# Message pass of a graph network: segment sum ahead of the counts on TensorE, the window add behind the joins on VectorE

## The chip, the cores and the metric

The kernel runs on one core of a Trainium2 chip. The metric is the time of one execution on the device, in microseconds (us). TensorE (PE) multiplies matrices, VectorE (DVE), ScalarE (ACT) and GpSimd (POOL) work on tiles in on-chip memory, SyncE (SP) only issues transfers. Each engine runs its own instructions in order, and engines wait for each other by counting semaphores.

## The reference

A graph has 12500 nodes and 412500 edges, sorted by destination. A message network and then two graph convolutions run over it. The change touches the first only:

```python
msg_in = jnp.concatenate([x[row], edge_attr], axis=-1)
h = msg_in @ W1 + b1
h = jax.nn.gelu(_layernorm(h, g1, be1), approximate=False)
msg = h @ W2 + b2
agg = jax.ops.segment_sum(msg, col, num_segments=x.shape[0])
u = jnp.concatenate([x, agg], axis=-1) @ Wu + bu
u = jax.nn.gelu(_layernorm(u, gu, beu), approximate=False)
```

The convolutions need, for each pair of a source and a destination block, how many edges lie between them (`segment_sum` of `h[src] * norm` over the same graph). The kernel makes these counts during the message pass and stores them in DRAM.

## The kernel before, in words

The edges are cut into 404 groups of 1024 (eight tiles of 128 edges, four chunks of two tiles). The message pass does one group a step; four steps (k = 0 to 3) make a ring, and every buffer of a group has four copies. Each engine's loop body is one ring long, ScalarE's is two rings long.

What happens to group s, and in which step:

- Step s - 2 and later, GpSimd: eight gathers of rows from the node table into `msg_rows` (L545). A buffer is free when the group four before it has been scaled.
- Step s, TensorE: the edge part, `edge_attr @ W1e`, for chunks 0 and 1, later 2 and 3 (L562, two buffers of two tiles). VectorE: four joins, gathered row + edge part (L638), row products and their sum for the variance (L644 to L656).
- Step s + 1 or s + 2: for two groups at once, the reciprocal root by three Newton rounds (L662 to L686), in even steps.
- Step s + 2: VectorE scales chunks 0 and 1 (L701) and shifts chunks 2 and 3 (L711), which ScalarE multiplies (L834); ScalarE does the four gelus (L843). VectorE also writes the one-hot tile of the destinations (`place`, L692).
- Steps s + 3 and s + 4, TensorE: the segment sum, four parts of two matmuls (L574), chunks 0 and 1 late in step s + 3, chunks 2 and 3 in step s + 4. VectorE then adds the sum to a window of 64 accumulator rows (`add`, L453), ScalarE stores that window in DRAM (L440), and only when the store has landed does it load the window of the next group (L447).

Beside this the counts are made. Once a step VectorE marks block codes (L736, six or four instructions) and in even steps source rows (L723), at the end of the step. In the next step TensorE makes nine counts (six if k = 0) of two matmuls each from the marks (L590) in two buffers, and ScalarE evicts each (L854). The first count waits for the marks, the third and each later one for the eviction two before it. After 33 counts SyncE stores the ring's 3 MB in DRAM (L511): it waits for the sixth eviction of the next step k = 0.

What sets the order is the order in which the code is written: `step` on TensorE (L595 to L617), `even_step` and `odd_step` on VectorE (L740 to L791), `step` on ScalarE (L858 to L879). `segment_sum(s - 4, k, ...)` stands for the group of four steps ago, `count_part(a, b)` for counts a to b - 1 of the step, `evict_part(a, b)` for their evictions. The edge part of chunk 2 waits for join 0, that of chunk 3 for join 1 (L558).

Of the kernel before, what the change touches and what calls it, by code (L numbers as in the profile page):

```python
# [460 lines left out]
def message_pass(nc, sh, a, m):  # L461

    with ExitStack() as ctx:
# [87 lines left out]
        def _(pe):  # L551
# [43 lines left out]
            def step(s, i, k):  # L595
                def count_part(first, last):
                    if k >= 1:
                        count(i, k - 1, first, last)
                    elif not isinstance(s, int):
                        count(i - 1, RING - 1, first, last)  # L600

                edge_part(s, i, k, (0, 1))
                count_part(0, 2)
                if not isinstance(s, int):
                    segment_sum(s - 4, k, (2, ))
                count_part(2, 4)
                if not isinstance(s, int):
                    segment_sum(s - 4, k, (3, ))
                count_part(4, 5)
                edge_part(s, i, k, (2, 3))  # L610
                count_part(5, 7)
                if not isinstance(s, int) or s >= 3:
                    segment_sum(s - 3, (k - 3) % RING, (0, ))
                count_part(7, 8)
                if not isinstance(s, int) or s >= 3:
                    segment_sum(s - 3, (k - 3) % RING, (1, ))
                count_part(8, 9)  # L617

            pe.sem_inc(summed, RING)
            ring_steps(pe, sh.G, step)  # L620
# [6 lines left out]
        def _(dve):  # L627
# [18 lines left out]
            def var_dot(s):  # L646
                dve.wait_ge(stat, s * 3 + 1)
                nc.vector.tensor_reduce(dot[:, 0, :], prod[:, :, :], AX.X, ALU.add).then_inc(stat, 1)
# [28 lines left out]
            def root_times(pair, r):  # L677
                dve.wait_ge(newton, pair * NEWTON + (3 + 3 * r))
                nc.vector.tensor_tensor(work[:, :, :], work[:, :, :], half[:, :, :], ALU.mult).then_inc(newton, 1)
# [60 lines left out]
            def even_step(s, i, k):  # L740
# [2 lines left out]
                root_shift(pair)  # L743
                join(s, i, k, 1)
                root_guess(pair)
                if not isinstance(s, int):
                    add(dve, s - 4, k)
                root_square(pair, 0)
                place(s - 2, (k - 2) % RING)
                root_times(pair, 0)  # L750
# [3 lines left out]
                root_square(pair, 1)  # L754
                var_products(s, i, k)
                root_times(pair, 1)
                var_dot(s)
                root_step(pair, 1)
                var_row(s, k)
# [11 lines left out]
            def odd_step(s, i, k):  # L771
                pair = i * 2 + k // 2 - 1
                kl = (k - 2) % RING
                join(s, i, k, 0)
                scale(s - 2, kl, pair, 0)
                join(s, i, k, 1)
                scale(s - 2, kl, pair, 1)
                if not isinstance(s, int):
                    add(dve, s - 4, k)
                place(s - 2, (k - 2) % RING)  # L780
                scale(s - 2, kl, pair, 2)
                join(s, i, k, 2)
                scale(s - 2, kl, pair, 3)
                join(s, i, k, 3)
                var_products(s, i, k)
                shift(s - 2, kl, 2)
                var_dot(s)
                shift(s - 2, kl, 3)
                var_row(s, k)
                var_eps(s, k)  # L790
                mark_codes(i, k)  # L791
# [36 lines left out]
        def _(act):  # L828
# [29 lines left out]
            def step(s, i, k, h, at):  # L858
# [5 lines left out]
                    elif not isinstance(s, int):  # L864
                        evict(i - 1, RING - 1, 1 - h, at if h else at - 1, first, last)

                evict_part(0, 2)
                if k % 2 and (not isinstance(s, int) or s >= 2):
                    multiply(s - 2, (k - 2) % RING, pair)
                evict_part(2, 5)  # L870
                if not isinstance(s, int):
                    store(act, s - 4, k)
                evict_part(5, 9)
                if k % 2 == 0 and (not isinstance(s, int) or s >= 2):
                    multiply(s - 2, (k - 2) % RING, pair)
                if not isinstance(s, int) or s >= 3:
# [1052 lines left out]
```

## Time and profile before

| | |
|---|---|
| median of three runs | 9806.88 us (9797.01 to 9808.05) |
| the profiled execution | 9805.07 us |
| its span | 9803.3 us |
| busy share: TensorE, VectorE, GpSimd, ScalarE | 77%, 58%, 56%, 35% |
| mean granted TensorE clock | 0.892 of full speed |
| message pass | from about 284 us to about 5782 us (first window load, last window store) |

The page cuts the span in 40 slices of 245 us. In slices 2 to 23 VectorE stands at 8 tenths, TensorE at 7, ScalarE at 5, GpSimd at 5: that is the message pass. Behind it TensorE is at 9 and VectorE at 1: the convolutions. A number in brackets behind a row is idle time of that engine just ahead of it, and who ended it. `x4` in a row of the timeline is a merged row of four instructions. Time in a row of the timeline counts from the start of the span.

### The profile page before, as it was taken

What the parts mean: (1) busy time and instruction counts of PE and PEld (TensorE: products, weight loads), DVE (VectorE), ACT (ScalarE), POOL (GpSimd) and SP (SyncE); (2) the same over time, 40 slices, a digit from 0 to 9 for tenths busy, and PEclk for the clock granted to TensorE, in tenths of its full rate; (3) what the DMA queues carried; (4) which work ended last, traced back from release to release, by engine and by line L of the source; (5) the groups of instructions that cost most, each with busy time, mean ns of one, the idle gap of its engine ahead of it and who ended that gap; (6) DMA issues with size and microseconds to landing.
All of it is one profiled execution on the core that took longest, in us unless ns stands there. A gap on an engine that the chain in (4) does not pass through costs nothing. (4 is left out here: it accounts for less than half of the span.)

```text
span 9803.3 us, 178473 instructions
## 1 busy us (share of the span) xinstructions
PE 7510.0 (77%) x42663; PEld 3458.9 (35%) x42663; DVE 5688.4 (58%) x15055; ACT 3402.2 (35%) x7109; POOL 5499.4 (56%) x5563
## 2 busy tenths in 40 slices
PE   4777777777777777777777774999999579999982
PEld 3222222222222222222222253444444244444441
DVE  5888888888888888888888866111111131111114
ACT  2555555555555555555555534000000020000002
POOL 0655555555555555555555521766666247666650
PEclk8888888888888888888888887999999789999995
DMA  5555555555555556555655554877777568777883
GB/s 196 182 185 178 184 179 181 181 181 182 178 185 177 186 175 187 175 188 175 187 175 188 175 166 162 256 249 247 245 244 244 135 215 257 250 248 248 252 218 100
DMA packets 1011073, 1939.60 MB, mean 198 GB/s; under 512 B 242422, under 2 KB 843759, under 8 KB 996592
## 3 DMA queue, kind: packets, MB, share of 16 engines
q1 hardware_dynamic: 621334, 1090.82, 33.0%
q0 software_dynamic: 266496, 757.95, 28.0%
q10 hardware_dynamic: 122560, 83.43, 2.9%
q8 instruction: 221, 3.62, 0.2%
q14 instruction: 462, 3.78, 0.1%
HBM read 1535.57 MB, written 396.02 MB: 197 GB/s over the span
## 5 line engine op out<-in xcount | busy, mean ns | idle before, releaser
L545 POOL DMA_INDIRECT msg_rows<-table,msg_idx x3232 | 3279.2, 1015 | 2216.7 <-DVE msg_hid L711 913.7
L1071 PE MATMUL conv_ps_dense<-conv_adj,split 128*128 128x484 bf16 x14112 | 3028.0, 374 | 180.4 <-DMA conv_adj<-counts 85.9
L1036 POOL DMA_INDIRECT conv_rows<-conv_table,conv_idx x2304 | 2201.7, 956 | 1569.9 <-issue 739.9
L590 PE MATMUL msg_ps_count<-msg_code_marks,msg_row_marks 128*128 128x363 bf16 x6666 | 1667.4, 365 | 1518.4 <-DVE msg_code_marks L736 1371.4
L854 ACT ACTIVATE msg_counts<-msg_ps_count 128x363 bf16<-128x363 f32 x3333 | 1596.8, 504 | 1900.3 <-PE msg_ps_count L590 1774.7
L574 PE MATMUL msg_ps_sum<-msg_hid,msg_onehot 128*64 128x257 f32 x6464 | 1976.9, 437 | 14.4 <-ACT msg_hid L843 14.4
L1071 PEld LDWEIGHTS conv_ps_dense<-conv_adj,split 128*128 128x128 bf16 x14112 | 1352.4, 97 | 1729.2 <-issue 179.1
L1094 DVE TENSOR_TENSOR cols<-cols,conv_ps_dense 128x11 f32 x2112 | 353.2, 167 | 1940.4 <-DVE cols L1094 1294.3
L590 PEld LDWEIGHTS msg_ps_count<-msg_code_marks,msg_row_marks 128*128 128x128 bf16 x6666 | 504.7, 106 | 2732.7 <-issue 1820.4
L1670 ACT ACTIVATE cols<-cols,colc 128x896 f32<-128x896 f32 x28 | 29.1, 1041 | 3551.4 <-DVE cols L1677 3551.2
L638 DVE TENSOR_TENSOR msg_rows<-msg_rows,msg_ps_e 128x576 f32<-128x576 f32 x1616 | 1204.7, 746 | 40.8 <-PE msg_ps_e L562 25.7
L574 PEld LDWEIGHTS msg_ps_sum<-msg_hid,msg_onehot 128*64 128x64 f32 x6464 | 856.3, 153 | 931.8 <-issue 663.0
L843 ACT ACTIVATE msg_hid<-msg_hid 128x512 f32<-128x512 f32 x1616 | 883.8, 618 | 282.2 <-DVE msg_hid L711 210.4
L736 DVE TENSOR_SCALAR msg_code_marks<-ramp,code 128x1089 bf16<-128x1089 f16 x2222 | 968.9, 506 | 8.6
L834 ACT ACTIVATE msg_hid<-msg_rows,msg_rstd 128x256 f32<-128x256 f32 x1616 | 682.8, 496 | 229.9 <-DVE msg_rstd L686 213.0
L701 DVE SCALAR_TENSOR_TENSOR msg_hid<-msg_rows,msg_rstd,msg_ps_const 128x256 f32<-128x256 f32 x1616 | 717.6, 476 | 7.1
L562 PE MATMUL msg_ps_e<-wm,msg_ea_t 32*128 32x288 f32 x6464 | 627.3, 455 | 55.9 <-DMA msg_ea_n<-in_ea_n 47.0
L453 DVE TENSOR_TENSOR msg_window<-msg_window,msg_ps_sum 64x257 f32<-64x257 f32 x404 | 170.3, 421 | 853.5 <-PE msg_ps_sum L574 838.1
L711 DVE TENSOR_TENSOR msg_hid<-msg_hid,msg_ps_const 128x512 f32<-128x512 f32 x808 | 539.7, 679 | 1.1 <-ACT msg_hid L834 0.4
L1094 DVE TENSOR_TENSOR cols<-cols,conv_ps_near 128x64 f32 x288 | 63.9, 222 | 778.7 <-PE conv_ps_near L1058 638.6
L562 PEld LDWEIGHTS msg_ps_e<-wm,msg_ea_t 32*128 32x128 f32 x6464 | 255.7, 184 | 312.0 <-issue 260.3
L723 DVE TENSOR_TENSOR msg_row_marks<-msg_ps_const,row_of 128x1536 bf16<-128x1536 f32 x202 | 326.8, 1618 | 0.0
(212 smaller groups left out, 3408.8 us busy)
## 6 DMA issues: line engine op xcount, KB each, us to landing
conv_adj<-counts SPq DMA_DIRECT2D x1344, 423.5 KB
counts<-msg_counts SPq DMA_DIRECT2D x101, 2964.5 KB, 9.7
msg_ea_t<-in_ea_t SPq DMA_DIRECT2D x404, 128.0 KB
msg_ea_n<-in_ea_n SPq DMA_DIRECT2D x404, 128.0 KB
msg_rows<-table,msg_idx POOLq DMA_INDIRECT x3232, 3.0
conv_rows<-conv_table,conv_idx POOLq DMA_INDIRECT x2304
msg_window<-acc ACTq DMA_DIRECT2D x404, 64.2 KB
acc<-msg_window ACTq DMA_DIRECT2D x404, 64.2 KB
```

The costliest lines, as they stand in the source:

```text
L545: nc.gpsimd.indirect_dma_start(rows[:, k, t, :], None, m["table"], bass.IndirectOffsetOnAxis(idx[:, k * TG + t:k * TG + t + 1], axis=0)).t ...
L562: last = nc.tensor.matmul(ps_e[:, c % 2, j, 0:TV], ea_t[r, k, t // QK, :], m["wm"][r, :], start=True, stop=True)
L574: ins = nc.tensor.matmul(ps_sum[k % 2], onehot[:, k, t, :], hid[:, k, t, :], start=(t == 0), stop=(t == TG - 1))
L590: ins = nc.tensor.matmul(ps_count[:, n % 2, 0:MW], row_marks[:, 2 * p + j, :], code_marks[:, p - PAIRS_OF[k][0], j, c * MW:(c + 1) * MW], ...
L638: nc.vector.tensor_tensor(r, r, ps_e[:, c % 2, :, 0:TV], ALU.add).then_inc(joined, 1)
L701: ins = nc.vector.scalar_tensor_tensor(out=hid[:, k, t, 0:H], in0=rows[:, k, t, 0:H], scalar=rstd[:, k % 2, t:t + 1], in1=be1, op0=ALU.mul ...
L736: nc.vector.tensor_scalar(code_marks[:, n, j, :], m["ramp"][:, :], m["code"][:, bass.ds(i * CT + (2 * p + j), 1)], None, ALU.is_equal).the ...
L834: ins = nc.scalar.activation(hid[:, k, t, 0:H], rows[:, k, t, 0:H], ACT.Identity, scale=rstd[:, k % 2, t:t + 1])
L843: nc.scalar.activation(h, h, ACT.Gelu).then_inc(activated, 1)
L854: nc.scalar.activation(counts[:, h, c * BANK_B:(c + 1) * BANK_B, p * SLOTS:(p + 1) * SLOTS], ps_count[:, n % 2, 0:MW].rearrange("p (b s) - ...
L1036: nc.gpsimd.indirect_dma_start(rows[:, r, t, :], None, m["conv_table"][layer], bass.IndirectOffsetOnAxis(idx[:, r * TG + t:r * TG + t + 1] ...
L1071: last = nc.tensor.matmul(ps_dense[k][:, 0:dense], m["split"][:, c * CH_B + b, q * D:(q + 1) * D], adj[:, n % A_RING, :, :, b * SW:(b + 1) ...
```

## The change

TensorE, in each step: the segment sum of chunks 2 and 3 of group s - 4 moves ahead of all counts, right behind the edge part of chunks 0 and 1. Three counts (they were five) then stand ahead of the edge part of chunks 2 and 3; the others are spread 2, 2, 2. VectorE: in odd steps the window add moves from behind the second scaling to behind the row products, in even steps from behind join 1 to behind the second half product of the root. `var_dot` and the first shift swap places in odd steps. ScalarE: evictions go by 3, 3, 3 instead of 2, 3, 4, so that multiply (odd steps) and store stand one eviction later.

```diff
--- before.py
+++ after.py
@@ -600,21 +600,17 @@
                         count(i - 1, RING - 1, first, last)
 
                 edge_part(s, i, k, (0, 1))
-                count_part(0, 2)
                 if not isinstance(s, int):
-                    segment_sum(s - 4, k, (2, ))
-                count_part(2, 4)
-                if not isinstance(s, int):
-                    segment_sum(s - 4, k, (3, ))
-                count_part(4, 5)
+                    segment_sum(s - 4, k, (2, 3))
+                count_part(0, 3)
                 edge_part(s, i, k, (2, 3))
+                count_part(3, 5)
+                if not isinstance(s, int) or s >= 3:
+                    segment_sum(s - 3, (k - 3) % RING, (0, ))
                 count_part(5, 7)
                 if not isinstance(s, int) or s >= 3:
-                    segment_sum(s - 3, (k - 3) % RING, (0, ))
-                count_part(7, 8)
-                if not isinstance(s, int) or s >= 3:
                     segment_sum(s - 3, (k - 3) % RING, (1, ))
-                count_part(8, 9)
+                count_part(7, 9)
 
             pe.sem_inc(summed, RING)
             ring_steps(pe, sh.G, step)
@@ -743,8 +739,6 @@
                 root_shift(pair)
                 join(s, i, k, 1)
                 root_guess(pair)
-                if not isinstance(s, int):
-                    add(dve, s - 4, k)
                 root_square(pair, 0)
                 place(s - 2, (k - 2) % RING)
                 root_times(pair, 0)
@@ -754,6 +748,8 @@
                 root_square(pair, 1)
                 var_products(s, i, k)
                 root_times(pair, 1)
+                if not isinstance(s, int):
+                    add(dve, s - 4, k)
                 var_dot(s)
                 root_step(pair, 1)
                 var_row(s, k)
@@ -775,16 +771,16 @@
                 scale(s - 2, kl, pair, 0)
                 join(s, i, k, 1)
                 scale(s - 2, kl, pair, 1)
-                if not isinstance(s, int):
-                    add(dve, s - 4, k)
                 place(s - 2, (k - 2) % RING)
                 scale(s - 2, kl, pair, 2)
                 join(s, i, k, 2)
                 scale(s - 2, kl, pair, 3)
                 join(s, i, k, 3)
                 var_products(s, i, k)
+                if not isinstance(s, int):
+                    add(dve, s - 4, k)
+                var_dot(s)
                 shift(s - 2, kl, 2)
-                var_dot(s)
                 shift(s - 2, kl, 3)
                 var_row(s, k)
                 var_eps(s, k)
@@ -864,13 +860,13 @@
                     elif not isinstance(s, int):
                         evict(i - 1, RING - 1, 1 - h, at if h else at - 1, first, last)
 
-                evict_part(0, 2)
+                evict_part(0, 3)
                 if k % 2 and (not isinstance(s, int) or s >= 2):
                     multiply(s - 2, (k - 2) % RING, pair)
-                evict_part(2, 5)
+                evict_part(3, 6)
                 if not isinstance(s, int):
                     store(act, s - 4, k)
-                evict_part(5, 9)
+                evict_part(6, 9)
                 if k % 2 == 0 and (not isinstance(s, int) or s >= 2):
                     multiply(s - 2, (k - 2) % RING, pair)
                 if not isinstance(s, int) or s >= 3:
```

TensorE in step k = 1, from its first instruction; L562 is the edge part, L590 counts, L574 the segment sum. Before:

```order
L79 ISA
L562 MATMUL msg_ps_e<-wm,msg_ea_t 128x288 x4
L584 ISA
L79 REGISTER_ALU
L590 MATMUL msg_ps_count<-msg_code_marks,msg_row_marks 128x363 x4
L572 REGISTER_ALU
L574 MATMUL msg_ps_sum<-msg_hid,msg_onehot 64x257 x2
L588 REGISTER_ALU
L590 MATMUL msg_ps_count<-msg_code_marks,msg_row_marks 128x363 x2
L584 REGISTER_ALU
L588 REGISTER_ALU
L590 MATMUL msg_ps_count<-msg_code_marks,msg_row_marks 128x363 x2
```

After:

```order
L79 ISA
L562 MATMUL msg_ps_e<-wm,msg_ea_t 128x288 x4
L572 REGISTER_ALU
L574 MATMUL msg_ps_sum<-msg_hid,msg_onehot 64x257 x2
L572 REGISTER_ALU
L574 MATMUL msg_ps_sum<-msg_hid,msg_onehot 64x257 x2
L584 ISA
L79 REGISTER_ALU
L590 MATMUL msg_ps_count<-msg_code_marks,msg_row_marks 128x363 x4
L588 REGISTER_ALU
L590 MATMUL msg_ps_count<-msg_code_marks,msg_row_marks 128x363 x2
L79 REGISTER_ALU
```

The four matmuls of L574 now stand ahead of the wait for marks (L584 ISA); the third count follows the first two directly.

VectorE in step k = 1, an odd one; L638 and L634 are joins, L453 the window add, L692 the one-hot tile, L701 a scaling. Before, from join 1 on:

```order
L638 TENSOR_TENSOR msg_rows<-msg_rows,msg_ps_e 128x2x288
L701 SCALAR_TENSOR_TENSOR msg_hid<-msg_rows,msg_rstd,msg_ps_const 128x256
L451 REGISTER_ALU
L452 ISA
L453 TENSOR_TENSOR msg_window<-msg_window,msg_ps_sum 64x257
L692 ISA
L692 TENSOR_TENSOR msg_onehot<-msg_ps_const,place 128x512
L701 SCALAR_TENSOR_TENSOR msg_hid<-msg_rows,msg_rstd,msg_ps_const 128x256
```

After, from join 3 on (L640 row products, L644 their sum, L707 a shift):

```order
L634 TENSOR_TENSOR msg_rows<-msg_rows,msg_ps_e 128x2x288
L640 TENSOR_TENSOR msg_prod<-msg_rows,msg_ea_n 128x256
L451 REGISTER_ALU
L452 ISA
L453 TENSOR_TENSOR msg_window<-msg_window,msg_ps_sum 64x257
L643 ISA
L644 TENSOR_REDUCE msg_dot<-msg_prod 128x8
L705 ISA
L707 TENSOR_TENSOR msg_hid<-msg_hid,msg_ps_const 128x2x256
L705 REGISTER_ALU
```

The add now stands behind four joins, the one-hot tile and the row products.

ScalarE in step k = 0 of the first half of its loop body, which has six evictions (L854, now L850); L439 and L440 are the store of the window, L834 and L830 the multiplies. Before, from the fifth eviction on:

```order
L854 ACTIVATE msg_counts<-msg_ps_count 128x33x11
L437 ISA
L439 ISA
L439 TENSOR_LOAD low
L439 ISA x2
L440 ISA
L440 DMA acc<-msg_window 64x257
L853 REGISTER_ALU
L854 ACTIVATE msg_counts<-msg_ps_count 128x33x11
L831 ISA
L832 REGISTER_ALU
L834 ACTIVATE msg_hid<-msg_rows,msg_rstd 128x256 x4
```

After, from the sixth eviction on:

```order
L850 ACTIVATE msg_counts<-msg_ps_count 128x33x11
L437 ISA
L439 ISA
L439 TENSOR_LOAD low
L439 ISA x2
L440 ISA
L440 DMA acc<-msg_window 64x257
L827 ISA
L828 REGISTER_ALU
L830 ACTIVATE msg_hid<-msg_rows,msg_rstd 128x256 x4
```

The store was ahead of the sixth eviction and now stands behind it.

## Rows read from the trace of the kernel before

**Rows 1.** Waits, 1000 to 5000 us: engine, line, releaser; total us, times, longest

```profile
DVE msg_window L453 <- PE msg_ps_sum L574: 606.3, 292, 3.2
```

**Rows 2.** Busy time from 1000 to 5000 us: PE, PEld, DVE, ACT, POOL, clock, DMA

```profile
1000.00:5000.00 4000.00, 2895.21 (x14187) 1168.30 (x14179) 3317.54 (x8199) 2254.95 (x4761) 2377.69 (x2343) 0.87 0.59 182
```

**Rows 3.** Timeline of VectorE over a ring: start us, us, engine, line

```profile
3001.25 0.74 DVE L638 TENSOR_TENSOR msg_rows<-msg_rows,msg_ps_e 128x576 f32<-128x576 f32 x1
...
3006.11 0.43 DVE L453 TENSOR_TENSOR msg_window<-msg_window,msg_ps_sum 64x257 f32<-64x257 f32 x1 [2.68 <-PE msg_ps_sum L574]
...
3009.47 0.50 DVE L644 TENSOR_TENSOR msg_prod<-msg_rows,msg_ea_n 128x256 f32<-128x256 f32 x1
...
3013.49 0.75 DVE L638 TENSOR_TENSOR msg_rows<-msg_rows,msg_ps_e 128x576 f32<-128x576 f32 x1
...
3018.33 0.41 DVE L453 TENSOR_TENSOR msg_window<-msg_window,msg_ps_sum 64x257 f32<-64x257 f32 x1 [3.19 <-PE msg_ps_sum L574]
...
3019.98 0.75 DVE L638 TENSOR_TENSOR msg_rows<-msg_rows,msg_ps_e 128x576 f32<-128x576 f32 x1 [0.48 <-PE msg_ps_e L562]
...
3030.25 0.75 DVE L638 TENSOR_TENSOR msg_rows<-msg_rows,msg_ps_e 128x576 f32<-128x576 f32 x1
...
3034.34 0.43 DVE L453 TENSOR_TENSOR msg_window<-msg_window,msg_ps_sum 64x257 f32<-64x257 f32 x1 [1.89 <-PE msg_ps_sum L574]
...
3042.54 0.74 DVE L638 TENSOR_TENSOR msg_rows<-msg_rows,msg_ps_e 128x576 f32<-128x576 f32 x1
...
3045.10 0.42 DVE L453 TENSOR_TENSOR msg_window<-msg_window,msg_ps_sum 64x257 f32<-64x257 f32 x1 [0.82 <-PE msg_ps_sum L574]
...
3046.20 0.74 DVE L638 TENSOR_TENSOR msg_rows<-msg_rows,msg_ps_e 128x576 f32<-128x576 f32 x1
...
3049.55 1.66 DVE L701 SCALAR_TENSOR_TENSOR msg_hid<-msg_rows,msg_rstd,msg_ps_const 128x256 f32<-128x256 f32 x4
3051.12 1.38 DVE L711 TENSOR_TENSOR msg_hid<-msg_hid,msg_ps_const 128x512 f32<-128x512 f32 x2
...
3056.46 0.74 DVE L638 TENSOR_TENSOR msg_rows<-msg_rows,msg_ps_e 128x576 f32<-128x576 f32 x1
```

**Rows 4.** Timeline of ScalarE over the same ring

```profile
3001.62 1.69 ACT L834 ACTIVATE msg_hid<-msg_rows,msg_rstd 128x256 f32<-128x256 f32 x4
...
3015.74 0.89 ACT L854 ACTIVATE msg_counts<-msg_ps_count 128x363 bf16<-128x363 f32 x2 [1.32 <-issue]
...
3018.20 0.89 ACT L854 ACTIVATE msg_counts<-msg_ps_count 128x363 bf16<-128x363 f32 x2 [1.57 <-issue]
...
3035.56 0.52 ACTq L440 DMA_DIRECT2D acc<-msg_window  x1
...
3040.45 2.19 ACT L843 ACTIVATE msg_hid<-msg_hid 128x512 f32<-128x512 f32 x4 [1.02 <-DVE msg_hid L711]
...
3042.55 0.86 ACT L854 ACTIVATE msg_counts<-msg_ps_count 128x363 bf16<-128x363 f32 x2
```

**Rows 5.** Timeline of TensorE, edge part of chunks 2 and 3, k = 0

```profile
3019.18 0.77 PE L562 MATMUL msg_ps_e<-wm,msg_ea_t 32*128 32x288 f32 x8
```

**Rows 6.** Timeline, sixth eviction of k = 0 and SyncE's store of counts

```profile
3020.89 0.51 ACT L854 ACTIVATE msg_counts<-msg_ps_count 128x363 bf16<-128x363 f32 x1 [1.09 <-PE msg_ps_count L590]
...
3021.63 0.35 SPq L511 DMA_DIRECT2D counts<-msg_counts  x1
```

**Rows 7.** Timeline behind the loop, stores (L440) and loads (L447) of windows

```profile
5748.54 0.35 SPq L511 DMA_DIRECT2D counts<-msg_counts  x1
...
5752.57 0.51 ACTq L440 DMA_DIRECT2D acc<-msg_window  x1
...
5758.57 0.52 ACTq L447 DMA_DIRECT2D msg_window<-acc  x1
...
5775.55 0.51 ACTq L440 DMA_DIRECT2D acc<-msg_window  x1
...
5778.31 0.51 ACTq L447 DMA_DIRECT2D msg_window<-acc  x1
```

## The prediction

> **What bounds the kernel now.** I read the totals of waits first, then the busy time of the engines over the same 4000 us, then the order of instructions of one ring (four steps, k = 3, 0, 1, 2). Between 1000 and 5000 us VectorE is busy 3317.5 us, ahead of TensorE (2895), GpSimd (2378) and ScalarE (2255) [rows 2]. Of the 682 us that VectorE isn't busy, 606.3 are one wait, that of the window add for the segment sum, 292 times [rows 1]. So a step lasts 4000 / 292.5 = 13.67 us and a ring 54.7 us, and the message pass is some 100 such rings (404 steps). The other half of the program, the convolution, isn't touched.
>
> In the ring shown, the first joins of the steps stand at 3001.25 (k = 3), 3013.49 (k = 0), 3030.25 (k = 1), 3042.54 (k = 2) and 3056.46. VectorE waits 2.68 us in k = 3, 3.19 and 0.48 in k = 0, 1.89 in k = 1 and 0.82 in k = 2 [rows 3]. Without these waits the steps take 12.24 - 2.68 = 9.56, 16.76 - 3.67 = 13.09, 12.29 - 1.89 = 10.40 and 13.92 - 0.82 = 13.10 us: a ring of 46.15. The cause of the wait is plain in the order: the segment sum of chunks 2 and 3, whose data is old, stands behind the first counts, which need the marks that VectorE makes last in the step before.
>
> **What the change removes.** TensorE now does both chunks of that sum ahead of the first count, in the time in which it waited for marks, and VectorE adds three joins later. Both take the 606 us away. If nothing else came in, a ring would fall from 54.7 to about 46.4 (busy 45.3, plus the 76 us of other idle time over 73 rings). What is late next is not on VectorE.
>
> **What it adds on ScalarE, odd steps.** ScalarE's store waits for the add, and all its work behind the store is in order: three evictions of counts, the load of the next window, the four gelus, then the first eviction of the next step. I count from an odd step's first join. The product ends at 9.97 - 1.25 - 2.68 (wait) - 0.46 (old place of the add) = 5.58 after it [rows 3], so the add ends at 6.0. Store: 0.79 after an add's end (3034.77 to 3035.56), so 6.8, and 0.6 to issue [rows 3, 4]. Three evictions: two take 0.86, the third waits for its count and takes 0.5 more, about 1.6 with that, so 9.0. Load and its issue: 1.02 between eviction and gelu, so 10.0; gelus 2.19 [rows 4]. The load also waits until the store has landed; in a quiet stretch the load follows a store by 2.76 us [rows 7], 0.15 more than the above. So the gelus end at 12.4. Before, they ended at 3042.64, which is 12.39 after that step's first join. ScalarE's part of an odd step isn't shortened at all, while VectorE leaves the step after 9.56 or 10.40 us: 2.84 or 2.0 us of ScalarE's work stick out into the even step.
>
> There the third count stands ahead of the edge part of chunks 2 and 3, and it needs the first eviction. From the end of the gelus to join 2: 0.42 until the first eviction is over (3042.55 + 0.51 - 3042.64), a count at 0.45 (estimated from the 0.86 of two evictions, which two counts feed), 0.80 from edge part to join (3019.18 to 3019.98): 1.67 us [rows 3 to 5]. VectorE wants join 2 at 46.20 - 42.54 - 0.82 - 0.42 = 2.42 [rows 3]. In k = 0 it gets it at 2.84 + 1.67 = 4.51, a wait of 2.1; in k = 2 at 3.67, a wait of 1.2. This cost doesn't stand in the profile of before (its nearest row is the 0.48 us of 3019.98); its bounds are 0, if gelus come earlier than I lay them, and 3.3, all of the 1.67 and more, if the store lands later amid gathers. I take the laid-out values.
>
> **Even steps, the multiplies.** In k = 2 the add ends two joins of 0.75 and a product of some 0.45 behind join 2, and lasts 0.42: 3.67 + 1.95 + 0.42 = 6.0. Store 6.8, three evictions end at 9.0, and only then come the four multiplies, 1.69 in all [rows 4], so that chunk 2 is there at 9.9 and chunk 3 at 10.7. VectorE's own scaling starts 49.55 - 46.20 + 0.42 = 3.8 after join 2 and lasts 1.66 [rows 3], to 9.1; its shift of chunk 3 (0.68 each) would start at 9.8 and starts at 10.7: 1.0 us more. In k = 0 only six counts are due, all ahead of the store, so the multiplies end at 10.0 and nothing waits; in half the rings, though, ScalarE stands 1.32 and 1.57 us for nothing that the profile names, as at 3015.74 and 3018.20 in the shown k = 0 [rows 4]. That step is the first of ScalarE's loop body, which is two rings long, so I charge 2.6 us in one ring of two, 1.3 a ring; before, part of it was hidden in the waits.
>
> **The counts write.** In k = 0 the store now stands behind the sixth eviction. SyncE sends the 3 MB of counts 0.23 us after that eviction (3021.63 behind 3020.89 + 0.51) [rows 6]; the store waits for the add and reads its address, so it will be issued during that write. Before, it stood one eviction ahead of it. The one store in the trace that was issued inside such a write is at the pass's end: the write at 5748.54, the store at 5752.57, and the load that waits for it only at 5758.57, 6.0 us after the store and 10.03 after the write [rows 7]. Taking 6.0 after the store (7.7 + 6.0 = 13.7), the gelus of k = 0 end at 16.5, 1.4 us into k = 1, and join 2 there (wanted at about 3.1) comes 0 to 1 us late; I charge 0.6. Its bounds are 0 and 4, the latter from the 10.03 us (below).
>
> The Trainium skill ("DMA: Bandwidth & Descriptors", section "Queues, rings and completion order") says that each DMA engine takes turns between its queues by whole packets. By that rule the price belongs to the store's own few packets and not to the rest of the write, and the sum stays as I have it, with 6.0 us; the trace has a single case and can't tell.
>
> **The sum.** Ring: 9.56 + 10.40 + (13.09 + 2.1 + 1.3) + (13.10 + 1.2 + 1.0) + 0.6 = 52.4 us. Against 54.7 that is 2.3 us a ring, 230 us in 100 rings. The profiled execution took 9805 us (its span 9803.3), as good as the median 9806.9, so the forecast is 9575 us.
>
> Other edits at nothing: GpSimd's gathers are busy 2378 / 292.5 = 8.1 us a step out of 13.1, and their buffers are freed by the scaling, whose place among the joins stays. The adds wait neither for the sum (done a step end earlier) nor for their window, loaded one step ahead. TensorE's work a step is 2895 / 292.5 = 9.9 us at a mean granted clock of 0.87, under the step; its cover is the 2 to 3 us left idle ahead of the marks, and if the clock fell for longer, counts would be late for the evictions.
>
> **The rivals.** (a) The forecast, ScalarE's order as the new tie, 9575. (b) VectorE is bound by itself: for it speaks that no other engine is busy over 59% of the stretch outside TensorE; against it the chain above. Ring 46.4, 8.3 x 100 = 830 off: 8975. (c) The chain is there but shorter: ScalarE's gaps of k = 0 hidden and no wait for multiplies. Ring 52.4 - 1.3 - 1.0 - 0.6 = 49.5: 9285. (d) Slower: the store of k = 0 isn't landed before the whole counts write. The write goes out at about 7.4, the load at 17.4, the gelus end at 20.2, that is 5.05 into k = 1 (k = 0 lasts 15.2); join 2 comes at 6.7 to 7.4 where 3.1 is wanted, a wait of about 3.9 in place of my 0.6. Ring 55.7, 1.0 us over before: 9905. It decides if the load stands more than about 8.4 us behind the store, since then the 2.3 us are used up. For it speaks that the one load behind such a write stood 6.0 us where the quiet one stood 2.76; against it, that the store went out 4 us into the write there, so that both readings fit. (e) All waits move and the ring stays: 9805.
>
> The Trainium skill has the rule that would bring (d) about: the same section says that a semaphore's increment lands only after every earlier write of that DMA engine, across its queues. By that the store, issued right behind the big write, is seen late, and the time would be the 9905 us.
>
> **How the numbers follow.** (a) 47%, (b) 6%, (c) 17%, (d) 25%, (e) 5%. The range reaches from (c) to just past (d), 9290 to 9920; the forecast's own is 9450 to 9700. A measurement here tells 0.2% (20 us, 0.2 us a ring) from no change. Faster 0.70, same 0.05, slower 0.25.
>
> **What would show it.** The wait of the window add for the segment sum: gone. VectorE's join waiting for the edge part: from next to nothing to 2 us in even steps. Its shift waiting for the multiplies in k = 2: about 1 us. ScalarE's load issued 2.8 us after the store in k = 1, 2, 3 and 6 us (or 10 after the counts write) in k = 0, and the join wait of k = 1 next to it. The forecast is wrong if the joins don't wait for the edge part, or if k = 1 waits for more than 2 us.

## The result, and the profile after

| | before | after |
|---|---|---|
| median of three runs | 9806.88 us | 10634.01 us (10612.3 to 10644.0) |
| ratio to before | 1 | 1.0843 (1.0814 to 1.0871) |
| span of the profiled execution | 9803.3 us | 10632.2 us |
| mean granted TensorE clock | 0.892 | 0.846 |

The change makes the kernel 8.4% slower. The forecast was 9575 us, 2.4% faster, and its range ended at 9920.

The wait that the change was to remove is gone: the row of the window add [rows 1] has no successor in the list of waits. Two others of VectorE stand there. The waits of the kernel after, 1000 to 5000 us (engine, line, releaser: total us, times, longest):

```profile
ACT msg_hid L839 <- issue: 913.3, 219, 10.6
...
DVE msg_rows L634 <- PE msg_ps_e L562: 822.3, 253, 7.4
...
DVE msg_hid L707 <- ACT msg_hid L830: 159.5, 101, 2.3
```

VectorE's joins now wait 822 us for the edge part, and its shifts 160 us for ScalarE's multiplies, together more than the 606 us of before. The first line is ScalarE standing ahead of its gelus; "issue" means that no instruction in the profile explains it. In the timeline below the load of the window, which waits for the store, stands in that gap. The same stretch by engine (PE, PEld, DVE, ACT, POOL busy with counts; clock, DMA share, GB/s), to be held against [rows 2]:

```profile
1000.00:5000.00 4000.00, 2717.91 (x12351) 1099.96 (x12350) 2941.19 (x7130) 1942.41 (x4137) 2060.02 (x2039) 0.80 0.51 157
```

In the same 4000 us 2039 gathers were made and not 2343: a step takes 4000 / 254.9 = 15.7 us (13.67 before), a ring 62.8. Every engine is less busy, and TensorE's clock is lower, 0.80 for 0.87: nobody has become the bound, everybody waits.

Where this is in the ring is seen by averaging the steps of 1000 to 3000 us of the timeline, 36 rings before and 32 after (us; the forecast's laid-out values in brackets):

| step | length before | length after | join waits for edge part | shift waits for multiplies |
|---|---|---|---|---|
| k = 0 | 15.7 | 18.0 (16.5) | 4.2 (2.1, and 1.3 from gaps) | 0.8 (0) |
| k = 1 | 12.8 | 17.2 (11.0) | 6.3 (0.6) | 0 |
| k = 2 | 14.1 | 17.2 (15.3) | 2.4 (1.2) | 1.7 (1.0) |
| k = 3 | 12.1 | 10.4 (9.6) | 0 | 0 |

The largest gap between forecast and chip is in k = 1. The timeline of the kernel after, from a step k = 0 into k = 1, all engines (start us, us, engine, line):

```profile
2990.43 0.35 SPq L511 DMA_DIRECT2D counts<-msg_counts  x1
...
2990.87 0.51 ACTq L440 DMA_DIRECT2D acc<-msg_window  x1
2991.59 1.70 ACT L830 ACTIVATE msg_hid<-msg_rows,msg_rstd 128x256 f32<-128x256 f32 x4 [1.30 <-DVE msg_rstd L682]
...
3001.58 0.51 ACTq L447 DMA_DIRECT2D msg_window<-acc  x1
3002.20 2.19 ACT L839 ACTIVATE msg_hid<-msg_hid 128x512 f32<-128x512 f32 x4 [8.90 <-issue]
3004.30 0.86 ACT L850 ACTIVATE msg_counts<-msg_ps_count 128x363 bf16<-128x363 f32 x2
...
3004.83 0.79 PE L590 MATMUL msg_ps_count<-msg_code_marks,msg_row_marks 128*128 128x363 bf16 x2 [6.69 <-ACT msg_counts L850]
3005.55 1.34 PE L562 MATMUL msg_ps_e<-wm,msg_ea_t 32*128 32x288 f32 x8
...
3006.93 0.75 DVE L634 TENSOR_TENSOR msg_rows<-msg_rows,msg_ps_e 128x576 f32<-128x576 f32 x1 [5.57 <-PE msg_ps_e L562]
```

Read from top to bottom this is one chain. The counts write goes out at 2990.43, the window store 0.44 us behind it. ScalarE does its multiplies, then stands 8.9 us; its load goes out at 3001.58, 10.7 us behind the store and 11.15 behind the write. Gelus, first eviction, third count (TensorE had waited 6.69 us for that eviction), edge part, and then VectorE's join, which waited 5.57 us. Over the rings from 1000 to 3000 us the load stands 10.7 to 12.4 us behind the store in k = 0 (mean 11.5), and 3.3 to 4.0 us in the mean of each other step (single ones 2.8 to 4.6). In the kernel before, the store of k = 0 was issued 1.3 to 1.4 us ahead of the write and the load came 4.8 to 5.0 us behind it, without a wait.

```profile
q1 hardware_dynamic: 80, 1.90, 93.8%
...
q1 hardware_dynamic: 16, 0.38, 290.1%
q10 hardware_dynamic: 16, 0.02, 13.8%
...
q1 hardware_dynamic: 16, 0.38, 198.3%
q10 hardware_dynamic: 16, 0.02, 9.9%
```

(A packet counts whole where it starts, so a short stretch can show over 100%.) For 4.8 us behind its issue the store moves nothing: 80 rows of the write go first. Then 16 rows of the store and 16 of the write start side by side, and again about 1 us later, and once more at 2997.70 to 2998.25. The last 16 rows of the store start from 2999.45 on, as the write's last rows end, and the load goes out 1.4 us behind the last packet. So the store was let in, but one short row for one long row, and a long row takes about 1 us. That it ends with the write lies in the numbers here: four to five of eight long rows ahead of it, the others between its own four. In the 32 rings its first row starts 4.3 to 5.2 us behind its issue, its last packet ends 1.15 to 1.6 us ahead of the load.

### The profile page after: what moved, and what is told of

The parts are those of the page before. It is cut to its first block and busy times, and to the rows that moved or that the text cites. A ratio compares the mean times of both kernels' runs of the same rounds, so it can differ in the third digit from the quotient of the medians.

```text
span 10632.2 us, 178473 instructions
## 1 busy us (share of the span) xinstructions
PE 7814.5 (73%) x42663; PEld 3592.8 (34%) x42663; DVE 5777.9 (54%) x15055; ACT 3376.1 (32%) x7109; POOL 5484.2 (52%) x5563
## 5 line engine op out<-in xcount | busy, mean ns | idle before, releaser
L590 PE MATMUL msg_ps_count<-msg_code_marks,msg_row_marks 128*128 128x363 bf16 x6666 | 1744.7, 380 | 1973.6 <-ACT msg_counts L850 1383.9
L850 ACT ACTIVATE msg_counts<-msg_ps_count 128x363 bf16<-128x363 f32 x3333 | 1584.8, 502 | 1662.4 <-PE msg_ps_count L590 1306.1
L634 DVE TENSOR_TENSOR msg_rows<-msg_rows,msg_ps_e 128x576 f32<-128x576 f32 x1616 | 1205.9, 746 | 1323.0 <-PE msg_ps_e L562 1306.9
L574 PE MATMUL msg_ps_sum<-msg_hid,msg_onehot 128*64 128x257 f32 x6464 | 1890.3, 430 | 15.1 <-ACT msg_hid L839 15.1
L590 PEld LDWEIGHTS msg_ps_count<-msg_code_marks,msg_row_marks 128*128 128x128 bf16 x6666 | 523.9, 107 | 3251.1 <-ACT msg_counts L850 1879.4
L574 PEld LDWEIGHTS msg_ps_sum<-msg_hid,msg_onehot 128*64 128x64 f32 x6464 | 867.7, 151 | 924.4 <-issue 643.9
L732 DVE TENSOR_SCALAR msg_code_marks<-ramp,code 128x1089 bf16<-128x1089 f16 x2222 | 993.2, 514 | 7.8
L562 PE MATMUL msg_ps_e<-wm,msg_ea_t 32*128 32x288 f32 x6464 | 883.2, 554 | 128.2 <-DVE msg_rows L634 70.2
L830 ACT ACTIVATE msg_hid<-msg_rows,msg_rstd 128x256 f32<-128x256 f32 x1616 | 682.8, 496 | 143.0 <-issue 80.8
L707 DVE TENSOR_TENSOR msg_hid<-msg_hid,msg_ps_const 128x512 f32<-128x512 f32 x808 | 533.3, 686 | 264.8 <-ACT msg_hid L830 242.1
L562 PEld LDWEIGHTS msg_ps_e<-wm,msg_ea_t 32*128 32x128 f32 x6464 | 353.8, 221 | 499.7 <-issue 285.9
L688 DVE TENSOR_TENSOR msg_onehot<-msg_ps_const,place 128x512 f32<-128x512 f32 x404 | 276.9, 685 | 4.7
```

The costliest lines, as they stand in the source:

```text
L562: last = nc.tensor.matmul(ps_e[:, c % 2, j, 0:TV], ea_t[r, k, t // QK, :], m["wm"][r, :], start=True, stop=True)
L574: ins = nc.tensor.matmul(ps_sum[k % 2], onehot[:, k, t, :], hid[:, k, t, :], start=(t == 0), stop=(t == TG - 1))
L590: ins = nc.tensor.matmul(ps_count[:, n % 2, 0:MW], row_marks[:, 2 * p + j, :], code_marks[:, p - PAIRS_OF[k][0], j, c * MW:(c + 1) * MW], ...
L634: nc.vector.tensor_tensor(r, r, ps_e[:, c % 2, :, 0:TV], ALU.add).then_inc(joined, 1)
L732: nc.vector.tensor_scalar(code_marks[:, n, j, :], m["ramp"][:, :], m["code"][:, bass.ds(i * CT + (2 * p + j), 1)], None, ALU.is_equal).the ...
L830: ins = nc.scalar.activation(hid[:, k, t, 0:H], rows[:, k, t, 0:H], ACT.Identity, scale=rstd[:, k % 2, t:t + 1])
```

## The experiments

All medians are of four runs (the write in 7 pieces: two); each ratio is to the kernel before, run beside it on the same chip, with its 95% interval. "Ring" is the mean distance between two counts writes from 1000 to 3000 us.

**The counts write held back.** The changed kernel, in which SyncE stores the counts only when the window store of that step has landed:

```diff
                 sp.wait_ge(evicted, done * (3 * SUB))
+                sp.wait_ge(win_sems[1], done * (RING * 16) - (RING - 1) * 16)
```

> The changed kernel, but SyncE also waits, before it stores the ring's counts, until the window store of the same step k = 0 has landed. Theory A (in k = 0 the window store is issued 0.3 us behind the 3 MB counts write and is seen to land only when that write has, 11.4 us later; the load, the gelus and the first eviction of k = 1 wait for it): store to load in k = 0 falls from 11.4 to about 4 us, the join wait of k = 1 from 6.35 to under 1 us, the ring from 62.8 to about 56.5, the time from 10634 to about 10000 us. The rest over the kernel before is the other stores' landing (3.3 to 4.1 us where I reckoned 2.76). Theory B (the counts write plays no part; ScalarE's order, 3-3-3 evictions and a late add, makes the 8%): store to load may fall but the time stays within 1% of 10634 us. Possible side cost: the window load now goes out beside the counts write, so the add of k = 1 could wait up to 2 us for its window.

Measured: 10002 us, ratio 1.0217 (1.0199 to 1.0234). Ring 56.7; store to load in k = 0 falls to 2.9 us, the other steps keep 3.1 to 4.0 in the mean; the join wait of k = 1 is gone (k = 1 lasts 11.1 us, the add in it waits 0.5 us for its window). The waits of this run:

```profile
DVE msg_rows L635 <- PE msg_ps_e L563: 489.0, 212, 5.1
```

Theory A holds, with its size. The 8% are two things: some 6% from one transfer behind another, and some 2% that stay. TensorE's clock is no rival for the 6%: the granted clock from 1000 to 5000 us is 0.81 here and 0.80 in the changed kernel.

**The kernel before with that store alone moved.** ScalarE's store in k = 0 one eviction later, nothing else:

```diff
-                evict_part(2, 5)
+                at_store = 5 if k else 6
+                evict_part(2, at_store)
                 if not isinstance(s, int):
                     store(act, s - 4, k)
-                evict_part(5, 9)
+                evict_part(at_store, 9)
```

> The kernel before with one thing of the change alone: in steps k = 0 ScalarE's window store stands behind the sixth eviction (the one that releases the counts write) instead of behind the fifth. Theory A: store to load in k = 0 goes from 4.9 to about 11.5 us, the gelus of k = 0 end 8 us later, at about 6 us into k = 1, the second half of k = 1's segment sum waits for it, some 4.5 us a ring, time about 10260 us. Theory B: one eviction's place costs nothing, 9807 us within 0.3%.

Measured: 10149 us, ratio 1.0364 (1.0347 to 1.0381), 3.6 us a ring. Its timeline from k = 0 into k = 1:

```profile
3027.68 0.35 SPq L511 DMA_DIRECT2D counts<-msg_counts  x1
...
3027.80 0.50 ACTq L440 DMA_DIRECT2D acc<-msg_window  x1
...
3039.21 0.51 ACTq L447 DMA_DIRECT2D msg_window<-acc  x1
```

The store is issued 0.12 us behind the write and the load 11.4 us behind the store (11.1 in the mean). One eviction's place costs 3.6% in a kernel that is otherwise untouched; it costs less there than in the changed kernel because there only the add of k = 1 waits longer (6.6 us, 2.4 before). I had expected 4.5 us a ring and 10260 us.

**Only that place put right in the changed kernel.**

```diff
-                evict_part(3, 6)
+                at_store = 6 if k else 5
+                evict_part(3, at_store)
                 if not isinstance(s, int):
                     store(act, s - 4, k)
-                evict_part(6, 9)
+                evict_part(at_store, 9)
```

> The changed kernel with one store moved: in steps k = 0 ScalarE's window store stands behind the fifth eviction, ahead of the sixth that releases the counts write; all other places stay (evictions 3, 3, 3). Theory A: the whole 11 us landing is a matter of this one place; the join wait of k = 1 goes, the join waits of k = 0 and k = 2 stay; about 9980 us, near the run with the write held back (10002 us). What then stays to ScalarE's order put back in full (9746 us) is the price of one eviction more ahead of the store and the multiplies in the other steps. Rival: the place in k = 0 alone gives 9746 us, and the other evictions' places cost nothing.

Measured: 9839 us, ratio 1.0055 (1.0038 to 1.0071), ring 54.9. The store of k = 0 goes out 1.3 to 2.0 us ahead of the write, and the load 3.3 us behind the store in the mean. I had expected 9980. Holding the write back costs more, 1.8 us a ring; 0.5 of it is the add's wait for its window in k = 1, the rest wasn't separated. 1.0843 / 1.0055 = 1.078: of the 8.4%, 7.8% are this one order of two transfers. The joins still wait:

```profile
DVE msg_rows L634 <- PE msg_ps_e L562: 476.4, 216, 4.8
```

**ScalarE's whole order put back.** Evictions 2, 3, 4 as before, TensorE and VectorE as changed.

```diff
-                evict_part(0, 3)
+                evict_part(0, 2)
...
-                evict_part(3, 6)
+                evict_part(2, 5)
...
-                evict_part(6, 9)
+                evict_part(5, 9)
```

> The changed kernel with ScalarE's order alone put back (evictions 2, 3, 4; the store behind the fifth, so ahead of the counts write). Theory A: in k = 0 the store is issued some 0.5 to 1 us ahead of the counts write and is seen after about 4 us instead of 11.4; the join wait of k = 1 (6.35 us) goes, as it did with the write held back (10002 us). Time about 9950 us, still slower than before, since the add stays late and ScalarE's tail of odd steps still sticks into the even ones (3 to 4 us join wait in k = 0 and k = 2). Theory B (late add alone costs nothing, the evictions' place did it all): under 9550 us, the time of TensorE's part alone.

Measured: 9746 us, ratio 0.9935 (0.9918 to 0.9952), ring 53.9. I had expected 9950; it lies between my two theories. ScalarE's eviction ahead of multiply and store costs 1.2% in the steps other than k = 0 (1.0055 to 0.9935); join waits 390.6 us instead of 476.4. In k = 0 the two runs have the same order. What is left over TensorE's part alone (0.9935 to 0.9754) is VectorE's part, the late add.

**TensorE's part alone.** The segment sum ahead of the counts and the edge part behind the third count; VectorE and ScalarE as before.

> The kernel before with TensorE's part of the change alone: segment sum of chunks 2 and 3 ahead of the counts, three counts ahead of the edge part; VectorE's add and ScalarE's store stay where they were, so the store stays ahead of the counts write. Theory A: the add no longer waits (606 us in 4000 gone), the store goes out early, the gelus of odd steps end 1 to 2 us into the even step, joins wait 1 to 2 us twice a ring: ring about 50, time about 9350 us, faster than before. Theory B (moving the segment sum or the edge part behind the third count is what hurts): 9900 us or more.

Measured: 9546 us, ratio 0.9754 (0.9738 to 0.9770), ring 52.1. Waits of VectorE in this run:

```profile
DVE msg_window L453 <- DMA msg_window<-acc: 244.6, 193, 2.8
DVE msg_rows L634 <- PE msg_ps_e L562: 150.7, 140, 3.5
...
DVE msg_hid L707 <- ACT msg_hid L830: 46.8, 97, 1.0
```

The add waits no more for the sum, as theory A says, but for the load of its window, which I had not listed. The gain is 245 us, of the 830 us of rival (b) that the removed wait alone would give, and also less than the 440 us that I had expected.

**VectorE's part alone.** The add behind the row products, TensorE and ScalarE as before.

```diff
                 root_guess(pair)
-                if not isinstance(s, int):
-                    add(dve, s - 4, k)
                 root_square(pair, 0)
...
                 root_times(pair, 1)
+                if not isinstance(s, int):
+                    add(dve, s - 4, k)
                 var_dot(s)
...
```

The cut shows the even step; the odd one is as in the change.

> The kernel before with VectorE's part of the change alone (the window add behind the row products). The add was reached 4.5 to 5.5 us into an odd step because the sum came late; wanted at 5.6 it should find the sum ready, so most of the 8.3 us a ring of add waits goes without any change on TensorE. But the store goes out later, and the joins of even steps hang on the second segment sum and on ScalarE's evictions ahead of the edge part: theory A, join waits of 1.5 to 3 us in k = 0 and k = 2, time 9650 to 9800 us. Rival: VectorE's part alone gives as much as TensorE's alone (9546 us).

Measured: 10991 us, ratio 1.1228 (1.1210 to 1.1247), ring 66.6. The add waits no more for the sum, but the times of both theories fall. The waits of ScalarE in this run, and the timeline of an odd step:

```profile
ACT msg_counts L854 <- issue: 1063.4, 272, 4.8
...
3003.31 0.43 DVE L453 TENSOR_TENSOR msg_window<-msg_window,msg_ps_sum 64x257 f32<-64x257 f32 x1
...
3004.54 0.51 ACTq L440 DMA_DIRECT2D acc<-msg_window  x1
3005.18 0.89 ACT L854 ACTIVATE msg_counts<-msg_ps_count 128x363 bf16<-128x363 f32 x2 [4.50 <-issue]
```

ScalarE stands about 4 us in each step ahead of its store, 1063 us in 4000 (69 before): the store waits for the add, and four of its nine evictions stand behind. TensorE's counts wait for these evictions and its next edge part for the counts; VectorE's joins wait 7.0 us in k = 0, 3.7 in k = 2 and 1.9 in the odd steps. The store is ahead of the write here in k = 0 and the load comes 3.2 to 3.7 us behind it, so the write has no part in this loss. That I had expected 9650 to 9800 here is the same mistake as in the forecast, in another place: I asked what the add waits for, and not who waits behind the one who waits for the add.

**The edge part ahead of the third count, with the write held back.** Against the run with the write held:

```diff
-                count_part(0, 3)
+                count_part(0, 2)
                 edge_part(s, i, k, (2, 3))
-                count_part(3, 5)
+                count_part(2, 5)
```

> The changed kernel with the counts write held back (10002 us) and with the edge part of chunks 2 and 3 ahead of the third count instead of behind it, so that join 2 no longer hangs on ScalarE's first eviction. Theory A (the join waits of k = 0 and k = 2, 3.85 and 3.04 us, are the path gelu, first eviction, third count, edge part): these waits go to under 0.5 us. ScalarE itself is then late with the multiplies, so the shift waits of k = 0 and 2 (0.8 and 1.3 us) grow by 1 to 3 us; net 3 to 4 us a ring, about 9650 us. Rival: ScalarE's order is the tie wherever it is read, the wait only moves to the multiplies, time within 1% of 10000 us.

Measured: 10008 us, ratio 1.0208 (1.0191 to 1.0225); without this edit 1.0217. The waits:

```profile
DVE msg_hid L708 <- ACT msg_hid L831: 433.9, 142, 6.2
DVE msg_rows L635 <- PE msg_ps_e L563: 147.7, 189, 1.5
DVE msg_window L453 <- DMA msg_window<-acc: 63.6, 69, 2.4
```

The join waits fall from 489 to 148 us, and the shift waits rise from 148 to 434. The rival holds: ScalarE's order is the tie wherever it is read, and taking the first place where VectorE reads it only moves the wait to the next.

**The counts write in 7 pieces.** The changed kernel, the write issued as 7 writes of a seventh of each row.

> The changed kernel with the counts write issued as 7 writes of one seventh each (rows of 3.4 KB instead of 23.7 KB, same bytes). If the DMA engines take turns between the queues by packets and the store's own few packets each wait for one long packet of the write, the store to load time in k = 0 falls from 11.4 to about 5 us and the time to about 10050 us. If the store's signal comes only when all of the write before it is through, it stays at about 11 us and the time at about 10630 us.

Measured: 9942 us, ratio 1.0156 (1.0134 to 1.0178). Its timeline in k = 0 (the first row is seven issues):

```profile
3023.83 6.25 SPq L514 DMA_DIRECT2D counts<-msg_counts  x7
...
3024.25 0.51 ACTq L441 DMA_DIRECT2D acc<-msg_window  x1
...
3029.72 0.51 ACTq L448 DMA_DIRECT2D msg_window<-acc  x1
```

The load stands 5.5 us behind the store here, 5.1 in the mean, instead of 10.7 to 12.4. Packets by queue from 3023.83 to 3026.10, and from 3026.10 to 3027.70:

```profile
q1 hardware_dynamic: 186, 0.58, 64.3%
...
q1 hardware_dynamic: 157, 0.48, 81.5%
q10 hardware_dynamic: 80, 0.07, 19.3%
```

All 80 packets of the store are through when 1.1 of the write's 3.0 MB have started. A row of the write takes 0.14 us now instead of 1, and the store's turns take 1.2 us from the first to the last instead of 5.1 (means): that is the row length, and the first reading of the expectation holds. The first row of the store starts 1.9 us behind its issue instead of 4.6 (mean); here the row length counts too, but SyncE also takes 6.25 us to issue the seven, so less of the write stands ahead, and these two weren't separated.

**Four tries at a faster kernel.** All have TensorE's new order with the edge part ahead of the third count. The first has nothing else:

> TensorE's part alone (9546 us) with the edge part of chunks 2 and 3 ahead of the third count. The join waits of k = 0 (1.83 us) and k = 2 (0.23) go, the waits of the add for its window load (1.46, 1.28, 0.45 us) stay or grow: ring from 52.1 to about 50.3, time about 9370 us. Rival: what the joins gain the add loses to its window load, which hangs on the store before: time within 0.3% of 9546 us.

Measured: 9677 us, ratio 0.9870 (0.9853 to 0.9886), slower than TensorE's part alone (0.9754). The add, now reached sooner, waits 280.0 us for its window load and the shifts 166.9 us for the multiplies. It is what the rival said in kind, and 1.2% worse, as the shifts wait too (46.8 us before this edit).

The second has the add one join later (behind join 2):

> As the one before (TensorE's part, edge part ahead of the third count), with VectorE's window add one join later than in the kernel before: behind join 2, not behind join 3 and the row products. If the add's wait for its window load (3.2 us a ring) is only a matter of 1.2 us of time, half or more of it goes: ring 48.5 to 49.5, time about 9230 us. Rival: the later add makes the store and all of ScalarE behind it later by the same time, and the loss comes back as join or shift waits: no faster than the kernel without it.

Measured: 9544 us, ratio 0.9733 (0.9717 to 0.9750). The waits:

```profile
DVE msg_hid L707 <- ACT msg_hid L830: 204.9, 116, 3.8
DVE msg_rows L634 <- PE msg_ps_e L562: 139.3, 192, 1.6
DVE msg_window L453 <- DMA msg_window<-acc: 49.7, 43, 1.8
```

The wait for the window load falls from 280 to 50 us, and half of the gain comes back as join and shift waits. With TensorE's part alone it is the fastest version here; the two intervals overlap.

The third has the add at its old place and, on ScalarE, the store behind the third eviction and the load ahead of the last two; the fourth adds the write in pieces:

```diff
-                evict_part(2, 5)
+                evict_part(2, 3)
                 if not isinstance(s, int):
                     store(act, s - 4, k)
-                evict_part(5, 9)
+                evict_part(3, 7)
+                if not isinstance(s, int) or s >= 3:
+                    load(act, s - 3, k + 1)
+                evict_part(7, 9)
```

> TensorE's part with the edge part ahead of the third count (9677 us), and on ScalarE the store one or two evictions earlier (behind the third) and the load ahead of the last two evictions instead of behind them. The add's waits for its window load (1.49, 1.78, 0.49 us a ring, 280 us in 4000) go; the load no longer stands between the last eviction and the gelus, where it waited for the store's landing. Ring 53.3 to about 49, time about 9280 us. Rival: ScalarE's total work sets the ring, so the waits come back as shift waits: within 1% of 9677 us.

> As the one before, with the counts write in 7 pieces. In k = 0 the load goes out beside the write; with one long packet per row it would land late. If that still costs in k = 1 after the earlier load, this is 50 to 150 us faster than the kernel without it; if the load has enough time, the same within 0.3%.

Measured: 9625 us, ratio 0.9833 (0.9816 to 0.9849), and 9613 us, 0.9823 (0.9806 to 0.9839). The wait for the window load falls from 280.0 to 44.1 us, but the shift waits rise from 166.9 to 313.2. The rival is right: ring and time hardly move (0.4%). With the load out of the way early, the pieces give nothing that can be measured.

The parts side by side:

| TensorE | VectorE | ScalarE | ratio |
|---|---|---|---|
| old | old | old | 1 |
| new | old | old | 0.975 |
| old | new | old | 1.123 |
| new | new | old | 0.994 |
| new | new | new, store of k = 0 ahead of the write | 1.006 |
| old | old | old, store of k = 0 behind the write | 1.036 |
| new | new | new (the change) | 1.084 |

## Why the prediction was wrong, point by point

**What bounds the kernel, and what the change removes.** Right: the add's wait for the sum [rows 1] is gone in all runs with TensorE's new order (at most 20 us of it are left). But I gave the removal to both parts together. TensorE's part alone does it and gains 2.5%; VectorE's part gains nothing and costs 2% on top of it (0.9754 to 0.9935).

**The counts write: the step that failed.** I charged 0.6 us a ring, from a load 6.0 us behind its store [rows 7]. Measured in k = 0: 10.7 to 12.4 us, and a join wait of 6.3 us in k = 1. The one store of the trace before had been issued 4 us into its write, and its 6.0 us fit two readings: a fixed price behind the store, or the end of the write. I took the first as the likelier, and gave the second, rival (d), 25%. The prediction says that the trace can't tell. It could, by the packets. From 5748.54 to 5756.50, and from 5756.50 to 5757.20, in the kernel before:

```profile
q1 hardware_dynamic: 128, 3.04, 90.4%
...
q10 hardware_dynamic: 80, 0.07, 31.5%
q1 hardware_dynamic: 16, 0.00, 1.1%
```

The store of 5752.57 didn't start a packet until all 128 rows of the write had: 64 of them, four for each DMA engine, went behind its issue. So the 6.0 us were no price of the store's own: they were the write's rows, four for each engine, that were ahead of it. Four rows ahead, and one more for each further row of the store, come near all eight of the write, which is rival (d). The runs show it: a store issued 0.1 to 0.4 us behind the write is waited for until 11.0 to 12.6 us behind the write. Putting the two the other way round is worth 7.8%.

The rule of the Trainium skill that stood beside rival (d) ("DMA: Bandwidth & Descriptors", "Queues, rings and completion order": a semaphore's increment lands only after every earlier write of that engine, across its queues) agrees with these runs: the load goes out 11.0 us and more behind the write. The runs don't need it, though, since the store's own last rows are that late. The rule there that the engines take turns by whole packets, beside which I had kept the 6.0 us, agrees with the trace too, with a turn of one row. What I drew from it was wrong: the store's "own few packets" are four rows for each engine, each behind a row of about 1 us, and they start only behind the four or five rows that are ahead.

Rival (d) itself was too small: 9905 us laid out for 10634 measured, 7.1 us a ring. Of these 2.9 are in k = 1, where the joins wait 6.3 us for 3.9; 1.9 in k = 2, 1.5 in k = 0 and 0.9 in k = 3. The write goes out 10.4 us into k = 0 (laid out 7.4), the load 11.7 us behind it (10.0), and the gelus end 7.0 us into k = 1 (5.05).

**ScalarE's tail in odd steps.** The mechanism was right, the terms mis-sized. Join waits with the write out of the way (the run with the store of k = 0 ahead): 3.9 us in k = 0 for 2.1 + 1.3, and 2.55 in k = 2 for 1.2. One reason shows: in odd steps the load stands 3.5 us behind its store in the mean in that run (3.8 and 4.0 in the changed kernel), and I took the 2.76 us of the quiet stretch [rows 7] with a bound above it that I didn't use. The ring without the counts term was to be 51.8 us; that run has 54.9. Of the 3.1 us, 1.8 are these join waits, 0.2 shift waits, and 1.1 lie in the steps themselves: I took a step's length less its waits for its length without them, and k = 3 so got 9.6 us, where 10.4 were measured with no wait in it.

**Multiplies.** Laid out 1.0 us in k = 2 and none in k = 0; measured 1.7 and 0.8, and 1.1 and 0.1 with the store of k = 0 ahead of the write. The place was right.

**What I cost at nothing.** Neither GpSimd's gathers nor the window's load was waited for by VectorE in the changed kernel. The load did become a wait where the add came early again (244.6 us with TensorE's part alone), so the sentence that adds don't wait for their window holds only as long as the add is late. TensorE's granted clock, the mean from 1000 to 5000 us, fell from 0.87 to 0.80. In the runs on the changed kernel without the long wait it is 0.81 to 0.84, and with the write held back 0.81 while the ratio falls from 1.084 to 1.022: so the long wait, and not the clock, carries that part. What the clock has in the rest wasn't separated.

**The range.** It ended 15 us past rival (d) and so had no room for a (d) on top of mis-sized waits elsewhere. Both errors had one sign, and both rest in part on the landing of a store read in a stretch quieter than the loop.

## What to carry to other kernels

Before an instruction is moved, look at what it is moved past on the DMA queues as well. A small store whose landing is waited for got, behind a large write, one short row for each long row of the write; the wait here was the long rows ahead of it on its DMA engine, four or five, and one more long row for each further row of the store. So count both in rows for each engine. One place earlier in ScalarE's order took 7.8% off here. Where a trace has one case of such a pair, count its packets by queue before a price is read from the issue times.

Where an engine in the middle (ScalarE here) waits for a moved instruction and has others' work queued behind that wait, the move must be priced at the end of its queue; in these runs a wait removed on one engine came back in part at the next place where that queue is read. And a landing time from the quiet end of this trace was a lower bound, to be used as one.

## What the runs showed of the hardware

- A 64 KB store issued 0.1 to 0.4 us behind a 3 MB write of another queue (rows of 23.7 KB) let a waiting load go only 10.7 to 12.4 us later; issued 1.3 to 2.0 us ahead of the write, the load went out 3.3 us behind the store in the mean.
- Between the two queues the packets started 16 and 16, one row of each for each DMA engine, behind 64 to 80 rows of the write that went first.
- With the write in rows of 3.4 KB and seven issues over 6.25 us all of the store's packets went through in the first 1.1 of 3.0 MB, and the same load went out 5.1 us behind the store in the mean.
- One store's landing, by the load behind it: 2.76 us in the quiet stretch; 3.8 and 4.0 us in the mean of the odd steps of the changed kernel, where ScalarE stood for it.
